# The forget-attention stage of an eight-core hybrid model kernel, re-laid out across its engines

### What is the reference?

```python
x = x + attn_a(layernorm(x)); x = x + ffn(layernorm(x))
x = x + forget(layernorm(x)); x = x + ffn(layernorm(x))
x = x + conv(layernorm(x));   x = x + local_ffn(x)
x = x + linear_attn(x);       x = x + local_ffn(x)

def forget(h):                     # scan over the 256 positions
    phi_q, phi_k = elu(q) + 1, elu(k) + 1;  f = sigmoid(h @ Wf.T + bf)
    S = f * S + outer(phi_k, v);   z = f * z + phi_k
    out = (phi_q @ S) / (phi_q @ z + 1e-6);   return out @ Wo.T + bo

def fp4_quant_dequant(x):          # blocks of 16
    scale = max(abs(x)) / 6.0
    idx = searchsorted(MID, abs(x / scale))
    return GRID[idx] * sign(x) * scale    # GRID 0 .5 1 1.5 2 3 4 6
def ffn(x): return fp4_linear(silu(fp4_linear(x, Wg)) * fp4_linear(x, Wu), Wd)
```

### What does the change do?

The sum over slots moves from VectorE to TensorE, which accumulates the weighed values of all slots in PSUM by multiplying with the identity; the division is applied to `dot` before weighing. The normalisation of the slots in this stage moves from GpSimd to ScalarE, as scale and shift, with GpSimd computing the shift. GpSimd weighs one token tile at a time. Rounding of the hidden values uses ScalarE for the absolute value and fused VectorE operations, and the residual of the forget branch is placed inside it. The addition of the epsilon takes a tile of constants as its second operand, in every stage that calls `norm_stats`. The filler counts inside the forget stage are lower. Declarations of semaphores and tiles are left out below.

```diff
+ROUND_UP = 1.03125 * 2.0 ** 22
+DOWN = 1.0 - 2.0 ** -24
...
-    "forget_out": 8,
-    "hidden": 5,
-    "down": 3,
-    "tokens_quantised": 2,
-    "taps": 4,
+    "forget_out": 3,
+    "hidden": 1,
+    "down": 1,
+    "tokens_quantised": 1,
+    "taps": 1,
...
+                def shift_of_batch(v, i, n=None):
+                    n = i if n is None else n
+                    rstd_of_batch(i, v)
+                    _, mv_, _, rstd_ = moments[v.prefix]
+                    pool.wait_ge(v.sem("rstd_ready"), v.at("rstd_ready", i, 1))
+                    pool.tensor_tensor(shifts[v.prefix][:], mv_[:, :, 0], rstd_[:], ALU.mult).then_inc(v.sem("mean_ready"), 1)
+                    pool.wait_ge(v.sem("mean_ready"), v.at("mean_ready", n, 1))
+                    pool.tensor_scalar(shifts[v.prefix][:], shifts[v.prefix][:], -1.0, None, ALU.mult).then_inc(v.sem("shift_ready"), 1)
...
                     pool.wait_ge(sems["dot_ready"], v.at("dot_ready", s, 1))
-                    pool.tensor_tensor(prod[:, 0:m].rearrange("p n (c d) -> p (n c) d", d=8),
-                                       cV[:, 0:m].rearrange("p n t (h d) -> p (n t h) d", d=8),
-                                       dot[:, 0:m].rearrange("p n (c o) -> p (n c) o", o=1).broadcast_to([P, m * hd, 8]),
-                                       ALU.mult).then_inc(sems["weighed"], 1)
+                    for t in range(NT):
+                        pool.tensor_tensor(prod[:, 0:m, t * C:(t + 1) * C].rearrange("p n (h d) -> p n h d", d=8),
+                                           cV[:, 0:m, t].rearrange("p n (h d) -> p n h d", d=8),
+                                           dot[:, 0:m, t * AH:(t + 1) * AH].rearrange("p n (h o) -> p n h o", o=1).broadcast_to([P, m, AH, 8]),
+                                           ALU.mult).then_inc(sems["weighed"], 1)
                 if kind == "forget":
                     vp, vq, vc = vals[n - 1], vals[n + 1], vals[n + 2]
                     weigh_values(v, 0)
-                    for k in range(NB):
-                        if k < OWN:
-                            quantise_tokens(*((vq, k - 1) if k else (vp, NB - 1)), k + NB - 1)
-                            norm_of_slot(v, k, k)
-                            weigh_values(v, k + 1)
+                    for k in range(OWN):
+                        quantise_tokens(*((vq, k - 1) if k else (vp, NB - 1)), k + NB - 1)
+                        shift_of_batch(v, k)
+                        weigh_values(v, k + 1)
+                        if k < 2:
+                            shift_of_batch(vp, NB - 2 + k, k)
                         else:
-
-                            rstd_of_batch(OWN)
-                        if k < 2:
-                            norm_of_slot(vp, NB - 2 + k, NB - 2 + k)
-                        if inside(k - 2) is not None:
-                            norm_of_slot(vq, k - 2, k - 2)
-                    norm_of_slot(vq, OWN - 1, OWN - 1)
+                            shift_of_batch(vq, k - 2)
+                    rstd_of_batch(OWN)
+                    shift_of_batch(vq, OWN - 2)
+                    shift_of_batch(vq, OWN - 1)
...
-                dve.tensor_scalar(var_[:], mv_[:, :, 1], EPS, None, ALU.add).then_inc(v.sem("var_ready"), 1)
+                dve.tensor_tensor(var_[:], mv_[:, :, 1], eps2[:], ALU.add).then_inc(v.sem("var_ready"), 1)
...
-            def quantise_shared(v, h, x, job):
+            def quantise_shared(v, h, x, job, between):
                 (vh, i), (vx, j, vin) = h, x
-                hidden, (_, src, first, nb, _) = Quantiser(vh, h_job(vh, i)), x_job(vx, j, vin)
-                ch, tokens = Chain(dve, v, "quant_chain", 0, q_quantise.links), 0
-                for k in range(Q_LINKS):
-                    hidden.step(ch)
-                    if k in (0, 1, 2, 5):
-                        if k == 5:
-                            dve.wait_ge(xq_scaled, job + 1)
-                        elif k:
-                            ch.wait(tokens)
-                        tokens = ch.mark(quantise_step(k, src, first, nb))
-                    if k in (3, 6):
+                (dsts, hidden, _, hb, free), (_, src, first, nb, _) = h_job(vh, i), x_job(vx, j, vin)
+                ch = Chain(dve, v, "quant_chain", 0, q_quantise.links)
+                for k in range(3):
+                    wide = ch.mark(quantise_step(k, hidden, 0, hb))
+                    tokens = ch.mark(quantise_step(k, src, first, nb))
+                    if k < 2:
+                        ch.wait(wide)
                         ch.wait(tokens)
-                        quantise_step(k, src, first, nb).then_inc(xq_recip if k == 3 else xq_binade, 1)
-                hidden.finish(ch).then_inc(vh.sem("hq_ready"), 1)
+                ch.wait(tokens)
+                quantise_step(3, src, first, nb).then_inc(xq_recip, 1)
+                scaled, scale = qv[:, 0:hb * FBL], qscale[:, 0:hb]
+                ch.wait(wide)
+                dve.scalar_tensor_tensor(blocks(scaled), blocks(hidden), DOWN, qrecip[:, 0:hb].broadcast_to([P, hb, FBL]),
+                                         ALU.mult, ALU.mult).then_inc(vh.sem("scaled_ready"), 1)
+                between()
+                dve.wait_ge(xq_scaled, job + 1)
+                ch.link(quantise_step(5, None, first, nb))
+                quantise_step(6, None, first, nb).then_inc(xq_binade, 1)
+                dve.wait_ge(vh.sem("abs_ready"), vh.at("abs_ready", i - (NB - 2 if vh is not v else 0), 1))
+                ch.link(dve.scalar_tensor_tensor(scaled, qabs, ROUND_UP, scaled, ALU.max, ALU.add))
+                ch.link(dve.scalar_tensor_tensor(scaled, qabs, ROUND_UP, scaled, ALU.max, ALU.subtract))
+                free()
+                at = 0
+                for dst in dsts:
+                    m = dst.shape[1]
+                    ins = dve.scalar_tensor_tensor(dst, blocks(scaled[:, at * FBL:(at + m) * FBL]), -1.0,
+                                                   scale[:, at:at + m].broadcast_to([P, m, FBL]), ALU.mult, ALU.mult)
+                    at += m
+                ins.then_inc(vh.sem("hq_ready"), 1)
                 q_quantise.links = ch.n
             def q_end(v, i, src, pooled=False):
                 dve.wait_ge(sems["c_phi"], v.at("c_phi", s, 1))
                 n = s + 1
                 q = cQ[:].rearrange("p t c -> p (t c)").rearrange("p (o c) -> p o c", o=1).broadcast_to([P, n, NT * C])
+                if s:
+                    dve.wait_ge(sems["yT_psum"], v.at("yT_psum", s, 0))
                 ch.link(dve.tensor_tensor(prod[:, 0:n], cK[:, 0:n].rearrange("p n t c -> p n (t c)"), q, ALU.mult))
                 ch.link(dve.tensor_reduce(dot[:, 0:n], prod[:, 0:n].rearrange("p n (c d) -> p n c d", d=8), AX.X, ALU.add))
                 if s:
                     dve.wait_ge(sems["decay_ready"], v.at("decay_ready", s, 0))
-                dve.tensor_tensor(dot[:, 0:n], dot[:, 0:n], decay[:, 0:n], ALU.mult).then_inc(sems["dot_ready"], 1)
-                return ch
-
-            def forget_sums(s, ch):
-
-                n, hd = s + 1, NT * 16
-                dve.wait_ge(sems["dot_ready"], v.at("dot_ready", s, 1))
+                ch.link(dve.tensor_tensor(dot[:, 0:n], dot[:, 0:n], decay[:, 0:n], ALU.mult))
                 ch.link(dve.tensor_reduce(cden[:], dot[:, 0:n].rearrange("p n c -> p c n"), AX.X, ALU.add))
                 ch.link(dve.tensor_scalar(cden[:], cden[:], 1e-6, None, ALU.add))
-
-                dve.wait_ge(sems["weighed"], v.at("weighed", s, 1))
-                ch.mark(dve.tensor_reduce(cnum[:], prod[:, 0:n].rearrange("p n c -> p c n"), AX.X, ALU.add))
                 ch.link(dve.reciprocal(cden[:], cden[:]))
-                if s:
-
-                    dve.wait_ge(sems["yT_psum"], v.at("yT_psum", s, 0))
-                dve.tensor_tensor(yC[:].rearrange("p t (h d) -> p (t h) d", d=8), cnum[:].rearrange("p (c d) -> p c d", d=8),
-                                  cden[:].rearrange("p (c o) -> p c o", o=1).broadcast_to([P, hd, 8]), ALU.mult).then_inc(sems["c_y"], 1)
+                dve.tensor_tensor(dot[:, 0:n], dot[:, 0:n], cden[:].rearrange("p (o c) -> p o c", o=1).broadcast_to([P, n, NT * 16]),
+                                  ALU.mult).then_inc(sems["dot_ready"], 1)
                 ch.close()
...
                     q_h(vp, NB - 2, Q_BANKS, 0.5)
-                    ch = forget_weights(vf, 0)
+                    forget_weights(vf, 0)
                     for k in range(OWN):
-                        forget_sums(k, ch)
...
-                    forget_sums(OWN, ch)
                     q_quantise(vq, [], [(vq, OWN - 1, vf)])
...
+            def norm_of_slot(v, n, slot):
+                act.wait_ge(v.sem("shift_ready"), v.at("shift_ready", n, 1))
+                rstd_, shift_ = moments[v.prefix][3], shifts[v.prefix]
+                for t in range(NT):
```

(55 more changed lines are left out.)

### What does the profiler show before the change?

The page is one execution under the profiler, slowest core; times in us unless marked ns, Lnnn a source line. Parts: engine busy times, 40 slices in busy tenths (PEclk is TensorE's granted clock), DMA queues, the critical chain, the costliest instruction groups (busy, mean ns, idle before and its releaser), DMA issues.

```text
span 695.1 us, 11124 instructions; the slowest of 8 cores (674.9 to 695.1 us)
## 1 busy us (share of the span) xinstructions
PE 617.3 (89%) x4035; PEld 410.4 (59%) x4035; DVE 485.6 (70%) x1250; ACT 354.9 (51%) x923; POOL 228.1 (33%) x271
## 2 busy tenths in 40 slices
PE   7789999999999989988889666878999999999987
PEld 5556766666666654545444443444866756948565
DVE  3258486966868666799999999977447434675573
ACT  3557677676776642344334323214746654147565
POOL 5543223333333232566556753213003000040120
PEclk9979999999999997799999987899888888888999
DMA  6920000000000000000000000000000000000000
GB/s 187 280 87 1 2 1 1 2 1 1 2 2 1 2 1 1 0 2 0 1 0 1 0 1 0 0 1 0 1 1 1 0 1 1 0 1 1 1 0 8
DMA packets 5568, 10.39 MB, mean 15 GB/s; under 512 B 2150, under 2 KB 4618, under 8 KB 5258
## 3 DMA queue, kind: packets, MB, share of 16 engines
q1 hardware_dynamic: 5514, 9.69, 4.7%
HBM read 9.55 MB, written 0.13 MB: 14 GB/s over the span
## 4 chain that ended last, share of the span: by engine, by line
PE 47%; DVE 32%; ACT 8%; issue 7%; SPq 2%; POOL 2%; DMA 1%; POOLq 0%; DVEq 0%; ACTq 0%
PE bank L1711 7%; PE bank L1721 5%; PE bank L1754 4%; DVE arena_setup L840 4%; SPq L478 2%; PE bank L2006 2%; ACT bank L1501 2%; ACT arena_prob L1407 2%; PE bank L1738 2%; DVE amax L826 2%; PE bank L1811 2%; PE bank L1703 2%; PE bank L2111 2%; PE bank L2021 2%; PE bank L2028 2%
## 5 line engine op out<-in xcount | busy, mean ns | idle before, releaser
L1754 PE MATMUL bank<-maskb,identb 128*128 128x512 bf16 x426 | 121.1, 412 | 0.3 <-DVE arena_history L763 0.3
L747 DVE TENSOR_REDUCE nmax<-bank 128x2 f32<-128x512 f32 (+1 forms) x96 | 61.7, 683 | 59.6 <-PE bank L1711 59.6
L1407 ACT ACTIVATE arena_prob<-bank,nmax 128x128 f32<-128x128 f32 (+1 forms) x256 | 90.7, 435 | 10.9 <-DVE nmax L747 10.9
L1398 ACT ACTIVATE arena_prob<-bank 128x512 f32<-128x512 f32 x96 | 57.9, 603 | 64.7 <-PE bank L1721 64.0
L1754 PEld LDWEIGHTS bank<-maskb,identb 128*128 128x128 bf16 x426 | 44.5, 105 | 41.8 <-issue 20.5
L1721 PE MATMUL bank<-ident,arena_prob 128*128 128x128 f32 x384 | 64.2, 291 | 3.6 <-ACT arena_prob L1398 3.6
L1721 PEld LDWEIGHTS bank<-ident,arena_prob 128*128 128x128 f32 x384 | 41.5, 143 | 27.4 <-issue 21.3
L1711 PE MATMUL bank<-arena_setup 32*128 32x256 f32 (+1 forms) x512 | 56.5, 349 | 0.0
L577 POOL TENSOR_TENSOR lrstd<-lvar,mhalf 128x1 f32<-128x1 f32 x12 | 6.6, 553 | 148.8 <-DVE lvar L1063 148.8
L1711 PEld LDWEIGHTS bank<-arena_setup 32*128 32x128 f32 x512 | 38.2, 189 | 15.7 <-issue 13.9
L1374 ACT ACTIVATE arena_setup<-bank 128x384 f32<-128x384 f32 x32 | 14.6, 503 | 56.3 <-PE bank L1998 55.7
(11 more groups left out here) (290 smaller groups left out, 1393.4 us busy)
## 6 DMA issues: line engine op xcount, KB each, us to landing
packF<-in_packF SPq DMA_DIRECT2D x1, 3122.0 KB
packG<-in_packG SPq DMA_DIRECT2D x1, 2560.0 KB, 13.9
X<-in_x_tiled SPq DMA_DIRECT2D x1, 768.0 KB, 6.6
arena_history<-in_const_masks_a SPq DMA_DIRECT2D x1, 512.0 KB, 7.3
X<-in_x_tiled SPq DMA_DIRECT2D x1, 256.0 KB, 3.4
arena_history<-in_const_rope SPq DMA_DIRECT2D x1, 256.0 KB
arena_history<-in_rows SPq DMA_DIRECT2D x1, 256.0 KB
arena_history<-in_const_masks_f SPq DMA_DIRECT2D x1, 192.0 KB
```

Of the source, the lines that this page charges most:

```text
L747: dve.tensor_reduce(out_[:, u, 0:heads], bank[SCORE_BANKS[u % 3]][:, 0:heads * keys].rearrange("p (h k) -> p h k", k=keys), AX.X, ALU.max, ...
L1398: act.activation(probT[:, u % 4], bank[WEIGHT_BANK][:], ACT.Copy).then_inc(sems["pt_copied"], 1)
L1407: ins = act.activation(prob[:, u % 2, m * keys:(m + 1) * keys], bank[SCORE_BANKS[u % 3]][:, m * keys:(m + 1) * keys], ACT.Exp, bias=nmax[: ...
L1754: pe.matmul(bank[b][:], identb[:], maskb[:, 0], start=True, stop=True)
```

### What were the times without the change?

| what | before |
|---|---|
| median, lowest and highest of the runs | 697.9, 696.62, 699.18 us |
| profiled execution, its own time | 696.89 us |
| its span, slowest core (all cores) | 695.1 us (674.9 to 695.1) |
| granted TensorE clock, core 0 / core 5 | 0.909 / 0.957 of full |
| PE busy | 617.3 us (89%), 4035 instructions |
| DVE busy | 485.6 us (70%), 1250 instructions |
| ACT busy | 354.9 us (51%), 923 instructions |
| POOL busy | 228.1 us (33%), 271 instructions |

### What happened to the run time?

The edit cost 7.2% of the run time.

The changed kernel takes 749.5 us (median of 9 runs, 747.62 to 750.69) against 698.9 us for the kernel before (median of 8 in the same comparisons): a ratio of 1.072, with a 95% interval of 1.0701 to 1.0738. The profiled execution took 749.43 us, its span is 747.6 us. Its eight cores took 741.6 to 747.6 us at a granted clock of 0.857 to 0.870.

A forecast was written before the change was run, and what follows sets the result against it. VectorE and the loop through it were taken to bound the forget stage. A late pass of 27.2 us against 24.6, over about five passes, costs 13 us; about 3 come back, so 10 more: 708 us, range 686 to 722.

The forecast's parts named there:

- the loop: Forget stage, late pass: residual ahead of rounding and ScalarE normalising before the next projection make one serial chain, 27.2 us.
- The saving on VectorE: Late forget-stage pass: some 6 us less VectorE work, from slot sum (3.2), epsilon add no longer waiting (2.2), fused rounding.
- this saving would not show, for the chain closes elsewhere: Late forget-stage pass: VectorE arrives long before the residual's input and stalls, while the pass becomes 2.6 us longer.
- The length of a late pass: Forget stage at seven slots, hand-over to hand-over: 27.2 us against 24.6, so 2.6 us longer.
- hand-over to weights ready: Start of the seven-slot pass: 7.2 us less 1.2 for the moved residual, plus 1.6 for the denominator: 7.6 us.
- forget projection: TensorE's projection in the seven-slot pass, taken from 374.18 to 376.86: 2.7 us.
- filler and slot sum: TensorE in the seven-slot pass: filler and fourteen summing matmuls, an estimated 2.6 us.
- a falling clock: Less filler could let the granted clock fall while TensorE waits for GpSimd, adding several microseconds to the late-pass chain.
- The early passes: Forget stage: loss counted over about five passes only, 13 us; work coming off an early pass put at 1 to 2.
- the first pass and the tail: Ends of the forget stage: slot sum vanishes and rounding of hidden values doesn't wait, giving back about 3 us.
- The other side: ScalarE and TensorE reach the output projection before VectorE asks: about 680 us; faster by over 2% had chance 0.18.

### Why the prediction missed: the loop was right, its clock and its early passes were not

**The cause.** The measured outcome, 749.5 against 698.9 us, comes from the order of work. The change put ScalarE's norm of one feed-forward slot ahead of the next forget projection, so that this projection waits for GpSimd's weighing and shift; and it put the forget residual, whose matmuls stand behind that projection in TensorE's order, ahead of the last rounding steps of the hidden values. A pass then ran as one serial chain round the engines: VectorE, which had waited 1.0 us for its residuals in 265 to 435 us, waited 45.6. With only these two positions mended (norm behind the projection, residual behind rounding), everything else kept, the kernel took 694.8 us. With the norm alone moved it took 720.9, with the residual alone 730.8 us. The residual alone gave the least because rounding then waited 40.5 us (again in 265 to 435 us) for the absolute value, which the change gave to ScalarE and placed behind the copy of the slot sum, so behind the projection as well. With both positions mended 23.7 us of that wait are left.

**The saving on VectorE: right in size, wrong in one reason.** I said that a late pass would have some 6 us less VectorE work. At seven slots it had 18.6 us against 24.1, so 5.5 less. The slot sum (3.2 us) is gone. The addition of the epsilon took 0.66 instead of 2.23 us, but not because it no longer waits, as I had said: it still ended only when the GpSimd operation under way ended (435.93 and 435.91 us). It waits less because GpSimd now weighs one token tile at a time, in operations of 1.74 us instead of 3.30. VectorE's busy time fell by 28 us in all.

**That this saving would not show, for the chain closes elsewhere: right.** I said that VectorE would reach the residual long before its input. It waits 12.8 to 14.8 us for it in the last two passes.

**The length of a late pass: wrong in size.** A pass runs from one hand-over of rounded hidden values (VectorE to TensorE) to the next. I forecast that the pass at seven slots would turn into one serial chain of 27.2 us, against 24.6 before; the chain was there, and it measured 34.3. Term by term, prediction first:

| piece of the seven-slot pass | forecast | measured |
|---|---|---|
| hand-over to weights ready | 7.6 | 7.5 |
| weighing | 3.3 | 3.4 |
| power, shift | 1.2 | 1.3 |
| norms on ScalarE | 0.6 | 0.9 |
| copies, taps, transposes | 2.3 | 1.3 |
| forget projection | 2.7 | 6.5 |
| filler and slot sum | 2.6 | 5.5 |
| output projection | 1.8 | 1.9 |
| residual, statistics, rounding | 5.1 | 5.9 |

The two TensorE terms carry 6.7 of the 7.1 us. I took the projection from a stretch that ran at or near the full clock; 2.7 also left out the first bias pair, and all four pairs take 3.5 at the full clock. In the loop the projection ran at a granted clock of 0.50, after 7 us in which TensorE was busy for 2.4. For the slot sum I counted fourteen matmuls; the trace records 28, which took 4.4 us here and 3.3 at the full clock, in the run with the old filler counts. So by my estimate 4.1 of the 6.7 us are the clock (3.0 and 1.1), and the rest is what I had left out or counted low. I named a falling clock as a risk of several microseconds and kept it out of the sum. It belonged in the sum: the chain I had drawn made TensorE wait for GpSimd in every pass. With all the old filler put back, the stage's clock was 0.86 instead of 0.73 (0.90 before the change), and the time fell by 9 us, to 740.7. That is a net: along the chain of waits of the six passes the matmuls other than filler took 15.3 us less, and the filler 11.0 more. And with the low filler kept, opening the loop (norms back on GpSimd, residual behind rounding) brought the clock to 0.87 without the old filler. So the clock's part is, by this estimate, some 15 of the 45.7 us that the six passes grew by, the smaller part, and it came back once the loop was open.

**The early passes: the step that failed most.** I counted about five passes of 2.6 us and let the first pass and the tail give 3 back. All six passes between the seven hand-overs of rounded hidden values grew, by 6.1, 8.9, 6.8, 4.8, 9.6 and 9.6 us, and neither end gave anything back: the first hand-over came 3.7 us later, and the tail took 286.8 us from the last hand-over on, 283.6 before. In an early pass weighing is short, and I took the loop for harmless there. But it closes through ScalarE alone: down and gate projections, 1.28 us table load, 1.63 us for the two norms, then the forget projection, slot sum, output, residual, rounding, all in a row. The right question was not only how long the longest chain is but whether the residual's input can still arrive within the time that VectorE needs to reach it. In the early passes it couldn't either, and not for the clock's sake: with the old filler one of them took 24.9 us at a granted clock of 0.91, where the same pass took 20.9 at 0.92 before the change. 1.7 of these 4 us are filler that it had on its chain beyond the changed kernel's; in the changed kernel, at 0.75, the pass took 27.7.

**The other side.** I gave 0.18 to 680 us, should ScalarE and TensorE reach the output projection before VectorE asks for it. That is the direction the kernel takes once both orders are opened: 685.5 us with the norms back on GpSimd and the residual behind rounding (12 us under before by medians), 694.8 us with the norms on ScalarE, where they take 1.7 us of each pass and one of them still stands ahead of the projection. Which of these makes the 9 us between the two was not run. With the norms on GpSimd the rest of the change gains, and the two placements hid it.

The Trainium skill, PSUM — Partial Sum Buffer, section "Engine vs sequencer instructions", calls the queues of ScalarE, VectorE and GpSimd strict FIFO. This case agrees with that: moving one pair of ScalarE instructions behind the next projection, with the same work on every engine and one wait of TensorE more, took 28.6 us off (749.5 to 720.9).

**What stays open.** The two effects aren't additive to the microsecond (29 and 19 alone, 55 together), since each leaves the other's half of the loop closed. What placing ScalarE's absolute value ahead of the copy of the slot sum would give was not run. How much the epsilon's form, the fused rounding and the slot sum each give in the open kernel was not run.

### What carries over to other kernels?

When work moves between engines, write down for each engine what now stands in front of what, and follow one pass around until it meets itself; an instruction that waits for a late result costs everything behind it in its engine's order, however short it is. A residual or other late input goes behind the work that doesn't need it. That holds for a helping operation too: the absolute value is 0.8 us of ScalarE's time, and rounding waited 40.5 us for it in 265 to 435 us when the residual alone was moved. Where a new chain makes TensorE wait for other engines, cost its matmuls at the lower clock as well: here the projection took 6.5 us in the last two passes of the loop, and 3.5 in the one of the six passes where it ran at the full clock.

### What did the runs show of the hardware?

Some VectorE and GpSimd operations took longer beside one another than alone. In the kernel after (timeline, one pass):

```profile
389.84 0.88 DVE L998 SCALAR_TENSOR_TENSOR arena_setup<-arena_setup 128x704 f32<-128x704 bf16 x1
390.00 1.30 POOL L641 TENSOR_TENSOR arena_setup<-arena_setup 128x256 f32<-128x256 f32 x1 [8.42 <-DVE arena_setup L856]
390.75 1.29 DVE L999 SCALAR_TENSOR_TENSOR arena_setup<-arena_setup 128x704 f32<-128x704 bf16 x1
...
395.26 1.76 DVE L1033 TENSOR_TENSOR arena_history<-arena_history,arena_prob 128x1536 f32<-128x1536 f32 x1
395.31 2.09 POOL L677 TENSOR_TENSOR decay<-decay,forget 128x160 f32<-128x160 f32 x1 [0.19 <-DVE forget L1026]
```

Two VectorE operations of the same shape took 0.88 and 1.29 us; the second began while a GpSimd operation went on until 391.30. In the kernel with the residual alone moved, GpSimd was done before they came: they took 0.89 and 0.89 us, and its two operations 0.72 and 0.73 instead of 1.30 and 1.25.

The addition of the epsilon shows the same. In the six-slot pass GpSimd's weighing of the first of its two tiles ran from 400.79 to 402.31; the addition began in it and ended at 402.32:

```profile
400.79 3.00 POOL L681 TENSOR_TENSOR arena_history<-arena_history,dot 128x768 f32<-128x768 f32 x2 [3.38 <-DVE dot L1042]
...
401.88 0.44 DVE L728 TENSOR_TENSOR hvar<-mv,eps 128x2 f32<-128x2 f32 x1
```

In other places, where GpSimd was not weighing, the same addition took 0.16 us. And GpSimd's small decay update took 2.09 us beside a 1.76 us VectorE operation; a larger one (192 columns) took 0.59 us in the kernel before, where VectorE was in a reduction with one input. The Trainium skill, SBUF — State Buffer, section "SBUF: two separate sides", says that the port pair which the two share is an exclusive lock held for the whole instruction, and that a VectorE operation with two SBUF inputs takes part in it against a GpSimd operation that reads SBUF; these rows agree. The fused rounding steps, 0.88 and 1.29 us, have about the times of the unfused ones before (0.81 and 1.31 on the chain of waits): what the fusing saves is the number of steps.

The second observation is that filler and waits moved the granted clock about alike: the stage ran at 0.73 in the closed loop with low filler, at 0.86 in the closed loop with the old filler, and at 0.87 with low filler and the loop open (0.83 where the norms stayed on ScalarE). But only the open loop was also short.
